# The mamba stage of a two-layer kernel, rebuilt: states in quarters, first copies by TensorE, scans in place

## The edit

An item now holds one of 32 channels and one of four quarters of the states in each partition, and its two halves of columns are two groups of 32 channels with the same states. So B and C of an item are one row of 512 columns, read twice. Steps and inputs take two groups.

- For the first half of the channels of pair 0, TensorE copies steps and inputs to all quarters, and ScalarE stores them. Every other half goes by DMA through a DRAM buffer, from which it is broadcast.
- In pair 0 nothing is filled by TensorE. In pair 1 twelve items are (before: four and eight). Their products are scaled by 64 ScalarE instructions from inputs that are kept transposed in SBUF; before they were 48 by both engines, straight from PSUM.
- The softplus of pair 1 goes through one PSUM bank, half after half.
- A scan's result stays in the ring. GpSimd multiplies all 16 items of pair 1 by C and 6 of pair 0 (before 8 and 7); it makes 13 + 4 products with B (before 11 + 8), and VectorE makes three (before one).
- The sums write four blocks of 32 rows where they wrote two of 64.

The diff, cut to its core:

```diff
--- before.py
+++ after.py
...
+        c_dup = sb("c_dup", [P, 2, NS, N])
+        prod2 = sb("prod2", [P, CH, NG, PARTS, QUAD])
...
-        BY_PE_OF = ((BY_PE,), (BY_PE, 2))
-        ON_PE_OF = tuple(tuple(i for i in range(ITEMS) if item(i)[1] in groups) for groups in BY_PE_OF)
-        ON_POOL_OF = ((0, 2, 4, 5, 6, 8, 12), (0, 2, 4, 5, 6, 8, 12, 13))
-        BUFFER = (0, 1, 2, 0, 1, 2, 0, 2, 0, 2, 0, 1, 2, 0, 1, 2)
...
+        SLABS_OF = (((2, 3, 0, 1), (3, 2, 0, 1)), ((2, 3, 0, 1), (3, 1, 0, 2)))
+        BY_PE_OF = (((), ()), ((3, 1), (3, 1, 0, 2)))
+        EARLY, BY_DVE = 2, 3
+        def item(n, i):
+            if n == 0 and i < 2 * EARLY:
+                return 0, SLABS_OF[0][0][i % 2], i // 2
+            return i // 8, SLABS_OF[n][i // 8][i % 8 // 2], i % 2
+        ON_PE_OF = tuple(tuple(i for i in range(ITEMS) if item(n, i)[1] in slabs[i // 8]) for n, slabs in enumerate(BY_PE_OF))
+        ON_POOL_OF = ((0, 7, 9, 11, 12, 14), (0, 1, 2, 3, 4, 5, 6, 7, 8, 9, 10, 11, 12, 13, 14, 15))
...
+        def prod_of(slab, c):
+            if slab in (1, 3):
+                return (prod if slab == 1 else prod2)[:, c]
+            groups = slice(0, NG // H2) if slab == 0 else slice(NG // H2, NG)
+            return (b_dup, c_dup)[c // 2][:, 0].rearrange("p s n -> p (s n)").rearrange(
+                "p (c g k d) -> p c g k d", c=2, g=NG, k=PARTS)[:, c % 2, groups]
...
+        def scaled_by_b(slab, c):
+            return [(prod_of(slab, c)[:, :, part, :],
+                     du_T[:, c, QUAD * groups_of(slab).start:].rearrange("p (g d) -> p g d", d=QUAD),
+                     b_col[:, c, part, slab:slab + 1]) for part in range(PARTS)]
...
+            def copied(to, source, j):
+                for g in range(SPI):
+                    at = QUAD * (SPI * j + g)
+                    last = nc.tensor.matmul(to[:, g], copies[at:at + QUAD].rearrange("p k d -> p (k d)"),
+                                            source[at:at + QUAD], start=True, stop=True)
+                return last
...
-                for s in range(SPI):
-                    for i in range(2):
-                        last = nc.tensor.matmul(yp[64 * i:64 * i + 64, :], fold[:], states[:, (2 * step + i) % RING, s, :],
-                                                start=False, stop=(q == 3 and s == SPI - 1), skip_group_check=True)
+                for i in range(2):
+                    for g in range(SPI):
+                        to = QUAD * (SPI * item(m, 2 * step + i)[2] + g)
+                        last = nc.tensor.matmul(yp[to:to + QUAD, :], fold[:], states[:, (2 * step + i) % RING, g, :],
+                                                start=False, stop=(q == 3), skip_group_check=True)
...
-            def fill(n, first, i):
-                group = item(i)[1]
-                source = prod if group == BY_PE else prod2
...
+            def less_lost(h):
+                pe.wait_ge(sp_log, h + 1)
+                nc.tensor.matmul(mp[:], neg_ident[:], absx[:, h, :], start=False, stop=False, skip_group_check=True)
+                nc.tensor.matmul(mp[:], ident[:], relux[:, h, :], start=False, stop=True, skip_group_check=True
+                                 ).then_inc(sp_sum, 1)
...
+            def fill(n, i):
+                h, slab, k = item(n, i)
+                if i == min(j for j in ON_PE_OF[n] if item(n, j)[1] == slab):
+                    pe.wait_ge(prods_out[slab], CH)
+                buffer_free(pe, n, i)
+                first_group = NG // H2 * h + SPI * k - groups_of(slab).start
+                for g in range(SPI):
                     for c in range(CH):
-                        last = nc.tensor.transpose(da[:, BUFFER[i], s, c * P:(c + 1) * P],
-                                                   source[:, c, s, 2 * h + g].rearrange("p k d -> p (k d)"), ident[:])
+                        last = nc.tensor.transpose(da[:, buffer_of(n, i), g, c * P:(c + 1) * P],
+                                                   prod_of(slab, c)[:, first_group + g].rearrange("p k d -> p (k d)"), ident[:])
                 last.then_inc(fill_done, 1)
...
-            turn(1)
+            pe.wait_ge(skip_ready, H2 + 4)
+            pe.wait_ge(first_ready, 1)
+            pe.wait_ge(tp_free, 2)
+            copied(tp, delta[:, 0, :], 0).then_inc(steps_copied, 1)
             pe.wait_ge(bc0_out, 1)
-            b_turned(yp[:]).then_inc(bt0_ready, 1)
-            pe.wait_ge(tp_free, 2)
+            copied(both, dd[:, 1, 0, :], 0).then_inc(inputs_copied, 1)
...
+            def scaled(slab, first=0, last=CH):
+                if first == 0:
+                    act.wait_ge(mp_free, T1 + 1)
+                    if slab in (0, 2):
+                        act.wait_ge(dbu_ready, pool_b(0, ITEMS - 1))
                         act.wait_ge(hc_pool, pool_c(0, ITEMS - 1))
                         act.wait_ge(hc_dve, dve_c(0, ITEMS - 1))
-                    last = act_scaled(mp, stage - MORE0, prod2, b_col2)
+                for c in range(first, last):
+                    for to, values, b in scaled_by_b(slab, c):
+                        ins = nc.scalar.activation(to, values, ACT.Copy, scale=b)
+                    ins.then_inc(prods_out[slab], 1)
...
+            def one_plus_ahead(h):
+                evacuate(DELTA0 + h)
+                nc.scalar.activation(absx[:, h, :], absx[:, h, :], ACT.Exp, scale=-1.0).then_inc(sp_exp, 1)
+                act.wait_ge(sp_exp, h + 1)
+                nc.scalar.activation(mp[:], absx[:, h, :], ACT.Identity, bias=1.0).then_inc(sp_one, 1)
+            def log_ahead(h):
+                act.wait_ge(sp_lost, h + 1)
+                nc.scalar.activation(mp[:], mp[:], ACT.Ln).then_inc(sp_log, 1)
+            def steps_ahead(h):
+                act.wait_ge(sp_sum, h + 1)
+                nc.scalar.activation(delta[:, h, :], mp[:], ACT.Copy).then_inc(mp_free, 1)
...
+            def keep_steps(j):
+                act.wait_ge(steps_copied, j + 1)
+                nc.scalar.activation(steps_and_inputs(0, j)[0], tp, ACT.Copy).then_inc(steps_kept, 1)
+            def keep_inputs(j):
+                act.wait_ge(inputs_copied, j + 1)
+                if j == 0:
+                    act.wait_ge(first_inputs, EARLY)
+                nc.scalar.activation(steps_and_inputs(0, j)[1], both, ACT.Copy).then_inc(inputs_kept, 1)
...
+                factors(0, 15)
+                evacuated(T1)
+                scaled(3, 0, 1)
+                factors(1, 0, 1)
+                scaled(3, 1, 4)
+                factors(1, 2, 3)
+                scaled(1, 0, 2)
+                factors(1, 4)
+                scaled(1, 2, 3)
+                factors(1, 5)
+                scaled(1, 3, 4)
+                scaled(0, 0, 1)
...
                 c(0, 0)
-                b(0, 6)
-                c(0, 2)
-                b(0, 7)
-                c(0, 4, 5)
-                b(0, 10)
-                c(0, 6)
-                b(0, 11)
-                c(0, 8)
-                b(0, 12, 13, 14)
+                b(0, 3, 4, 5, 6, 7, 8, 9, 10, 11, 12)
+                c(0, 7, 9, 11)
+                b(0, 13)
                 c(0, 12)
-                b(0, 15)
-            def second_pair():
+                b(0, 14, 15)
+                c(0, 14)
                 b(1, 0, 1)
-                c(1, 0)
+                c(1, 0, 1)
                 b(1, 4, 5)
-                c(1, 2, 4, 5)
-                b(1, 10)
...
+                        dve.wait_ge(first_inputs, i + 1)
...
-                to = ring if on_pool(n, i) else buffer
-                nc.vector.tensor_tensor_scan(to.rearrange("p s t -> p (s t)"), factors.rearrange("p s t -> p (s t)"),
+                if n == 0 and i < EARLY:
+                    factors = states[:, RING - EARLY + i]
+                nc.vector.tensor_tensor_scan(ring.rearrange("p s t -> p (s t)"), factors.rearrange("p s t -> p (s t)"),
                                              inputs.rearrange("p s t -> p (s t)"),
                                              0.0, ALU.mult, ALU.add).then_inc(scan_done, 1)
...
                 dve.wait_ge(scan_done, ITEMS * n + i + 1)
-                nc.vector.tensor_tensor(states[:, i % RING], da[:, BUFFER[i]], c_dup[:, par, s0:s0 + SPI, :], ALU.mult
+                nc.vector.tensor_tensor(states[:, i % RING], states[:, i % RING],
...
-            def dve_scaled(source, half):
-                dve.wait_ge(turned0_ready, half + 1)
-                dve.wait_ge(bt0_out, 1)
-                for to, values, b in scaled_by_b(source, half):
-                    last = nc.vector.tensor_scalar(to, values, b, None, ALU.mult)
-                last.then_inc(prods0_out[half], 1)
...
+            def first_b(i):
+                _, slab, j = item(0, i)
+                if i < EARLY:
+                    dve.wait_ge(inputs_copied, 1)
+                    inputs = both
+                else:
+                    dve.wait_ge(inputs_kept, j + 1)
+                    inputs = steps_and_inputs(0, j)[1]
```

(145 more changed lines are left out.)

598 lines of the change are left out of this document (237 added, 361 removed).

## The computation

```python
u = silu(conv(u) + conv_b)                       # 3 taps along the tokens
delta, b, c = split(u @ x_proj_w, [256, 272])
delta = softplus(delta @ dt_proj_w + dt_proj_b)
a = -exp(A_log)
h = exp(d_t[:, :, None] * a) * h + d_t[:, :, None] * b_t[:, None, :] * u_t[:, :, None]   # each token
y_t = einsum('bds,bs->bd', h, c_t)
y = (y + u * D_param) * silu(x_gate)
return y @ out_proj_w
```

## Where the time went without the edit

| | us |
|---|---|
| median of 3 runs | 213.88 (213.37 to 216.48) |
| profiled execution | span 212.0 |
| first scan starts, first scan of pair 1, last scan ends | 37.24, 91.75, 141.3 |
| VectorE busy, 36 to 92 and 92 to 143 | 53.45 of 56, 50.72 of 51 |
| ScalarE busy in the same stretches | 43.97, 25.70 |
| GpSimd busy | 44.20, 32.64 |
| TensorE busy, with its granted clock | 41.18 (0.76), 44.14 (0.77) |
| an eviction of 128x512 on VectorE (at 44.75) | 0.73 |
| span 143 to 212: TensorE busy | 58.85 of 69 |

### Profiler output for the unedited kernel

The page is one execution under the profiler, slowest core; times in us unless marked ns, Lnnn a source line. Parts: engine busy times, 40 slices in busy tenths (PEclk is TensorE's granted clock), DMA queues, the critical chain, the costliest instruction groups (busy, mean ns, idle before and its releaser), DMA issues.

```text
span 212.0 us, 2472 instructions; the slowest of 8 cores (207.7 to 212.1 us)
## 1 busy us (share of the span) xinstructions
PE 176.5 (83%) x798; PEld 104.5 (49%) x798; DVE 168.2 (79%) x316; ACT 117.0 (55%) x240; POOL 97.7 (46%) x62
## 2 busy tenths in 40 slices
PE   7589896679679975769889939997889899999970
PEld 6432452353134322143175724434553679999960
DVE  2283855999579989999999999999948793454684
ACT  2066637994795289784980528101249422453584
POOL 1040005669996947929599940714024980000000
PEclk9999998568888886767888875788888888889996
DMA  6900299998004064999800000099300000000003
GB/s 89 247 20 0 64 226 176 233 213 191 4 0 111 0 130 126 250 235 269 352 5 3 0 0 2 0 338 325 133 0 0 0 0 3 0 2 3 0 0 99
DMA packets 7564, 20.40 MB, mean 96 GB/s; under 512 B 960, under 2 KB 3520, under 8 KB 6656
## 3 DMA queue, kind: packets, MB, share of 16 engines
q1 hardware_dynamic: 7552, 20.25, 37.1%
HBM read 15.40 MB, written 0.66 MB: 76 GB/s over the span
## 4 chain that ended last, share of the span: by engine, by line
PE 26%; DVE 21%; POOL 19%; DMA 12%; SPq 7%; ACT 7%; issue 6%; DVEq 0%; POOLq 0%; ACTq 0%
POOL states L1131 11%; PE banks L1580 8%; DMA dup<-dd 7%; POOL states L1140 7%; DVE banks L1217 5%; DVE states L1217 5%; DVE states L1226 4%; SPq L1415 4%; PE banks L1592 4%; DMA dup<-in_conv_w 4%; PE banks L1601 3%; SPq L1422 3%; PE banks L670 3%; PE banks L374 2%; POOL hs L1769 1%
## 5 line engine op out<-in xcount | busy, mean ns | idle before, releaser
L1131 POOL TENSOR_TENSOR states<-b_dup,dup 128x1024 f32<-128x1024 f32 x19 | 44.5, 2358 | 20.5 <-DMA dup<-dd 18.2
L1140 POOL TENSOR_TENSOR states<-states,c_dup 128x1024 f32<-128x1024 f32 x15 | 35.5, 2372 | 25.5 <-DVE states L1217 21.9
L752 PE MATMUL banks<-states,fold 128*64 128x512 f32 x128 | 39.7, 752 | 4.1 <-DVE states L1226 4.1
L945 ACT ACTIVATE banks<-dup,conv_pack 128x512 f32<-128x512 f32 x40 | 25.5, 679 | 15.0 <-DVE states L1226 5.4
L1217 DVE TENSOR_TENSOR_SCAN states<-banks,states 128x1024 f32<-128x1024 f32 x10 | 22.6, 2273 | 2.2 <-ACT banks L945 2.2
L1217 DVE TENSOR_TENSOR_SCAN banks<-banks,states 128x1024 f32<-128x1024 f32 x10 | 22.7, 2280 | 0.8 <-ACT banks L945 0.8
L752 PEld LDWEIGHTS banks<-states,fold 128*64 128x64 f32 x128 | 9.3, 161 | 27.2 <-issue 17.4
L1226 DVE TENSOR_TENSOR states<-banks,c_dup 128x1024 f32<-128x1024 f32 x17 | 20.3, 1210 | 0.2
L1217 DVE TENSOR_TENSOR_SCAN banks<-states,banks 128x1024 f32<-128x1024 f32 x7 | 15.9, 2277 | 0.0
L1706 DVE TENSOR_TENSOR hx<-gl,banks 128x256 f32<-128x256 f32 x16 | 6.7, 421 | 11.2 <-ACT gl L1664 8.4
L945 ACT ACTIVATE states<-dup,conv_pack 128x512 f32<-128x512 f32 x24 | 15.5, 726 | 0.0
(11 more groups left out here) (177 smaller groups left out, 328.9 us busy)
## 6 DMA issues: line engine op xcount, KB each, us to landing
dup<-dd SPq DMA_DIRECT2D x16, 256.0 KB, 9.2
c_dup<-bc_rows SPq DMA_DIRECT2D x8, 512.0 KB, 12.0
b_dup<-bc_rows SPq DMA_DIRECT2D x10, 256.0 KB, 6.0
dup<-in_wuT SPq DMA_DIRECT2D x1, 2048.0 KB, 8.6
c_dup<-in_wgT SPq DMA_DIRECT2D x1, 2048.0 KB, 10.1
dup<-in_wdT SPq DMA_DIRECT2D x1, 2048.0 KB, 14.5
X<-in_x SPq DMA_DIRECT2D x2, 256.0 KB, 5.7
dup<-in_delta_pack SPq DMA_DIRECT2D x1, 512.0 KB, 6.3
```

Of the source, the lines that this page charges most:

```text
L752: last = nc.tensor.matmul(yp[64 * i:64 * i + 64, :], fold[:], states[:, (2 * step + i) % RING, s, :], start=False, stop=(q == 3 and s == S ...
L945: ins = nc.scalar.activation(factors[:, s, :], dup[:, par, 0, h, g, :], ACT.Exp, scale=decay[:, col:col + 1])
L1131: nc.gpsimd.tensor_tensor(states[:, i % RING], b_dup[:, par, s0:s0 + SPI, :], dup[:, par, 1, h, g, :].unsqueeze(1).broadcast_to([P, SPI, N ...
L1140: nc.gpsimd.tensor_tensor(states[:, i % RING], states[:, i % RING], c_dup[:, par, s0:s0 + SPI, :], ALU.mult).then_inc(hc_pool, 1)
```

## Forecast, written ahead of the run

VectorE was taken to set the pace through the mamba stage, with the experts a fixed tail. From 213.9 us, 13 were saved (5 at the start, about 8 of VectorE's work) and 7 of new waits added: 208.0 us, range 203.0 to 214.0.

## Measured

New time over old: 1.223, so slower.

The changed kernel takes 261.69 us (median of 4 runs, 259.83 to 262.22) against 213.62 us for the kernel before: 1.223 times as long, with a 95% interval of 1.213 to 1.233. The profiled execution has a span of 259.9 us.

The account below looks back on a forecast made before the run.

Parts of the forecast that it names:

- B's rows come last, at 29.5 us, and the first scan starts at 32: Start of the mamba stage: B's rows, issued at 24.2 us, arrive at 29.5, so the first scan starts 5 us earlier.
- The copies of steps and inputs: Start: the first scan had waited 5.0 us for these copies; TensorE makes the first ones, which were 8 DMAs.
- Products with C fall from 17 to 10, 8 us less, all of them in pair 1: VectorE's work in pair 1: seven fewer products with C at 1.15 us each save 8 us.
- Two more products with B, 2.4 us, and 1.4 us of steps come in: VectorE's work added to the mamba stage: two products with B, 2.4 us, and the second half's steps, 1.4 us.
- GpSimd has 39 products at 2.37 us: GpSimd: 39 products instead of 34, twenty in pair 1, 47 us there against VectorE's some 43 us of work.
- The sums should halve, as four groups of columns run side by side: TensorE's sums: four groups of 32 columns run side by side where two of 64 did, halving them.
- 2 us of new waits at the first scans and 1 or 2 around the softplus: Parts of the 7 us of new waits given back: 2 us at the first scans, 1 or 2 around the softplus.
- 3 or 4 us of new waits in pair 1 until the first fills come: Pair 1, part of the 7 us given back: TensorE's fills, twelve buffers instead of eight, wait for 64 ScalarE products.
- VectorE time saved reaches the end: Whole kernel: the experts follow the mamba stage as a fixed tail, so VectorE time saved should shorten the total.
- The rival named for the other side: Pair 1: queueing stalls the ring of eight slots, 60 us instead of 49, 219 us total; slower by over 2% given 0.08.

## Afterwards

### Why the prediction was wrong

The forecast was 208.0 us, from 203 to 214, faster; measured were 261.7 us, slower by 22%. The main cause is not in any term of its sum: **the copies that replicate rows to four blocks of 32 partitions are single DMAs whose slowest (outermost) dimension is 4, and each runs on 4 of the 16 DMA engines.** With them written as four DMAs of 32 partitions, same bytes and same way, the kernel took 230.8 us: 30.8 of the 48 us. In the changed kernel a quarter of the DMA engines were busy (share 0.26, four packets in flight) at 100 GB/s while VectorE stood idle 18.9 us for rows of C, though a single unreplicated DMA of the same 512 KB kept nearly all engines busy, at some 390 GB/s; the kernel before, with rows of C and B replicated by DMAs of slowest dimension 2, went from 213.5 to 298.3 us, at 52 GB/s. The Trainium skill, "DMA: Bandwidth & Descriptors", section "Why a DMA increments its semaphore by 16 and not by 1", says that the number of engines is the largest one up to 16 that divides the sizes of each access pattern's slowest dimension that isn't 1; the shares of 0.26 and 0.13 here agree with 4/16 and 2/16.

Point by point:

- *B's rows come last, at 29.5 us, and the first scan starts at 32.* This is the first step that failed, and in the same way: the forecast timed the new DMAs as if they were the old ones. The rows let the first product start at 32.6 us and the first scan at 37.2. In blocks of 32 the product started at 28.6 and the scan at 32.2 us, so the structure of the term was right. The copies that TensorE took over were four DMAs, though, and not eight: the first half of the channels of pair 0.
- *The copies of steps and inputs* had no term of their own behind the first scans: they were put at nothing, without a reason, and that is the step that cost most. They grew from 1 to 2 MB for each half of the channels, and 2 MB at 100 GB/s are an estimated 21 us. They held up everything issued after them: a copy that took 3.1 us alone took 15.3 behind them, and with only B and C in blocks of 32 the kernel still took 259.5 us.
- *Products with C fall from 17 to 10, 8 us less, all of them in pair 1.* The count was right (eight fewer in pair 1, one more in pair 0) and the size was wrong, because the duration was carried over from products that read PSUM. With the results left in the ring both inputs lie in SBUF, and such an instruction and one of GpSimd exclude each other. The ten took 21.4 us where the seventeen had taken 20.3. In the kernel before, leaving the results in the ring, and nothing else of the change, brought its 17 products from 20.3 to 30.3 us and the time from 214.8 to 224.0 us. The Trainium skill, "SBUF — State Buffer", section "Who interferes with whom", says that a VectorE instruction with two SBUF inputs contends with a GpSimd instruction that reads SBUF, while one with at most one SBUF input, outside the two-port modes, doesn't. The trace agrees: with the results of nine scans put back into PSUM, the nine products that read them there took 1.20 to 1.23 us, and the one left with both inputs in SBUF took 3.11.
- *Two more products with B, 2.4 us, and 1.4 us of steps come in.* Their work was right, but instructions like them suffer the same: with the DMAs in blocks of 32 one product with B took 3.17 us instead of 1.22, and three instructions that make the inputs, of 512 columns each, 2.1 to 2.8 us instead of 0.69.
- *GpSimd has 39 products at 2.37 us.* They had means of 2.48 and 2.60 us, for the same reason.
- *The sums should halve, as four groups of columns run side by side.* Four did run side by side, but the sums fell by 38%: 39.7 to 24.8 us of TensorE. TensorE was not what set the pace.
- *2 us of new waits at the first scans and 1 or 2 around the softplus*: with the DMAs in blocks of 32 they were 1.9 and 2.0 us.
- *3 or 4 us of new waits in pair 1 until the first fills come*: this held up once the DMAs were repaired: pair 1 took 46.3 us from first scan to last, 49.6 before, VectorE's work there was the forecast 43 us, and the waits for fills were 2.0 us. In the changed kernel pair 1 took 56.2 us; VectorE waited 7.6 us there for GpSimd, and 3.3 just ahead of it, and GpSimd had waited for late copies of steps and inputs.
- *VectorE time saved reaches the end*: the tail after the last scan is indeed fixed, 70.7 us before and 71.5 after. But with the DMAs in blocks of 32 and the results of nine scans put back into PSUM, 7.7 us less work on VectorE did not shorten the kernel (below).

The rival named for the other side (products, fills and GpSimd queueing in pair 1 up to 60 us, 219 us in all) was not what happened either: 40.5 of the 47.9 us were lost in pair 0, and with the DMAs in blocks of 32 pair 1 was faster than before.

What is left with repaired DMAs, 17 us over the kernel before, sits in pair 0: 80.7 us from its first scan to the first of pair 1, against 54.5. Of these 26.2 us, 21.2 are busy time of VectorE (73.3 against 52.1) and 5.0 idle time (7.4 against 2.4); an earlier first scan and a shorter pair 1 win some back. In that trace VectorE's instructions with both inputs in SBUF took, over what they need alone, 11.5 us in the ten products with C (23.6 less 10 x 1.21), 2.0 in the product with B, 5.3 in the three inputs (7.4 less 3 x 0.69) and 1.7 in a scan (3.97 less 2.28): 20.5 us. It waited another 4.3 us for the second half of C, which is issued behind the steps of the second half of the channels. So nearly all of the added busy time is instructions that last longer, and most of the added idle time is that wait. This is an account by durations, as no run took either away without adding another wait. How much of the 20.5 us could be had back was not shown: with nine of the ten results put back into PSUM, VectorE's work fell by 7.7 us, but ScalarE waited 10 us more for buffers, and the time rose from 231.1 to 235.7 us.

### What to carry to other kernels

When a layout changes from two blocks of partitions to four, look at the slowest, outermost dimension of every DMA that serves it before counting its bytes: one call for all blocks is shorter in the source and confines the copy to as many engines as there are blocks, and it delays the DMAs issued behind it as well. The sign in a profile is a DMA share that sits at 4/16 or 2/16 for a long stretch while engines wait. And before taking a duration over from the old kernel, check where both inputs of the instruction lie: moving a result from PSUM to SBUF, beside a busy GpSimd, brought a product from 1.2 us to as much as 3.4.

### What was not expected of the hardware

- The rate didn't fall as far as the number of engines. Four engines moved about 100 GB/s and two 52 GB/s, 25 or 26 each, while all sixteen, in the kernel before from 36 to 46 us, moved 231 GB/s, 14 each. The unreplicated copy from SBUF to DRAM moved some 390 GB/s on all sixteen, 24 each. So something other than the engines bounds the replicating copies on all sixteen; the runs don't show what.
- A DMA of 512 KB on few engines holds the queue that issues it: four took 11 to 13 us to issue, 2.7 to 3.3 us each, and sixteen of 128 KB on all engines 10 us, 0.6 us each. These 2 MB hold the queue for 10 us or more either way.
- Two engines that exclude each other slow both: GpSimd's instructions, 2.39 us at most before, reached 3.35 us, and a product with B even 4.08 us, with the DMAs in blocks of 32.
- Nine faster products didn't pay for PSUM buffers that come free after the product instead of after the scan: 7.7 us less work on VectorE, 10 us more waiting on ScalarE, and 4.6 us more in all.
